# A two-layer graph network on one core: first two steps reordered, spread sums of W2 moved to the adjacency's bank

## The chip, the core and the metric

One core of a Trainium2 chip runs the whole program. The metric is the device time in microseconds, median of the runs shown. Five engines run from queues of their own, each in the order of its program: TensorE (PE, with its weight loads PEld), VectorE (DVE), ScalarE (ACT), GpSimd (POOL), and SyncE (SP), which here only issues transfers. They meet through semaphores alone.

## What is computed

64 graphs of 128 nodes with 256 features. adj is 128 x 128 per graph, about 3% of it (and the diagonal) not zero.

```python
deg = adj.sum(-1); agg = (adj @ x) / max(deg, 1e-6)
x1  = layernorm(x + relu(concat([x, agg]) @ W.T))            # W: 256 x 512
H   = (adj != 0);  w = adj[row 0]
Dn  = 1 / (H @ w);  Be = 1 / H.sum(axis=nodes)
hyper(v, W, b) = Dn * (H @ (Be * (H.T @ (v @ W.T)))) + b
h   = layernorm(relu(hyper(x1, W1, b1)), gamma, beta)         # W1: 512 x 256
out = layernorm(x1 + hyper(h, W2, b2) + x1)                   # W2: 256 x 512
```

## The kernel before, in words

Graphs are taken two at a time: 32 pairs, c = 0 to 31. A program step t holds work of several pairs at once: y and p of pair t, u of pair t, h and q of pair t - 1, f of pair t - 2, the last norm of pair t - 3. `run` calls each engine's `step` for t = 0 to 34, unrolled; nothing plans the order: it is the order written out, and conditions such as `is_step(i, c, 1)` (true in step 1 only) and `later(i, c, 2)` (from step 2 on) set what is different in the first steps. In every wait, `nth` counts how often a semaphore has been raised by then.

Products in float32 are made of three passes of float32r parts: ScalarE rounds a value to its high part (`copy_x_t`, `high_parts`, `copy_u`, `copy_yb`, `high_w2`), VectorE or GpSimd subtracts it to get the low part (`low_part`, `low_parts`, `low_yb`, `low_u`, `low_h`, GpSimd's own `low_part`), and `product` multiplies high by high, high by low and low by high.

The values, in order, per pair:

- `turn_x` (L1037) turns x into `ps_x_t` (bank 2); ScalarE `copy_x_t` (L504), VectorE low part (L625). `y_product` (L1062, 128x512) gives y and its second half yb in banks 3 and 4.
- `turn_adj` (L1053, L1055): H turned with its counts into bank 1, the adjacency over its row sums turned into bank 0. It needs `scale_adj` (ACT, L468), which needs `invert_sums` (DVE). ScalarE copies them (`copy_adj_t` L459 and L460, `scale_edges` L475 and L477, after VectorE's `invert_counts`, L701 and L703), GpSimd takes adj_t's low part (L404).
- `neighbours` (L1062, 128x256 from yb and adj_t) adds p = adj x yb into y. `add_y` (DVE, L758), `gather` (L709), `merge` (L716, L718), `inverse_root` (POOL, L400) and `norm1` (DVE, L768) make x1 of it.
- `edge_products` (L1093) gives G = H Be H^T in bank 5, 0:256. `scale_g` (DVE, L696) multiplies it by dn, spread over the partitions (`dn_wide`). dn comes from `mask_hub` (DVE, L684); for pairs 0 and 1 TensorE spreads it (`spread_dn`, L936) and ScalarE copies it (L522), from pair 2 on SyncE writes it to DRAM and reads it back widened (`store_dn`, `spread_dn` of SyncE; later transfers stand behind it in the queue).
- `move_u` (L1072) gives u = G x1 in bank 5 (all of it), which is why the G of the next pair waits for u's low part (`s_u_t`).
- z = W1 u (L1062, 128x256 from u_t) in banks 6 and 7, two parts each. `relu_h` (ACT, L486, high part L490), `low_h` (DVE, L723), `square_h` (ACT, L494), `sum_squares` (POOL, L303, L305), turned by TensorE (L1172) for the sum over the hidden features.
- q = h W2 (L1158) in banks 6 and 7. Its g = 0 half goes to bank 6, its g = 1 half to bank 7, so that half waits for all four relus. In step 1 it is made in the order `H_ORDER`: high parts 0 and 1 with low parts 0 and 1, then high parts 2 and 3, then low parts 2 and 3, each for both graphs. `scale_q` (DVE, L734), f = G q (L1139), `add_residual` (L745).

gamma and beta are folded into W2 once, in steps 0 and 1: `sum_w2` (PE, L945) gives the column sums of gamma W2 and beta W2 in bank 2, `copy_sums` (ACT, L538, L539) copies them, `spread_sums` (PE, L936 at 26 us) spreads them over the partitions into `ps_w2_sum` and `ps_beta`, `centre_w2` (DVE, L639, four operations) makes w2g of W2 and the first, `copy_beta` (DVE, L646) copies the second, `high_w2` (ACT, L545, four) and the low parts (POOL, L404, four) split w2g. In the kernel before, the two spread sums lie in banks 6 and 7, the banks of z. So z of pair 0 waits for all of the centring and for beta's copy, and q of pair 0 for the four low parts:

```python
if is_step(i, c, 1):
    pe.wait_ge(s_centred, KH)
    pe.wait_ge(s_beta_w2, 1)
pe.wait_ge(s_u_t, nth(i, c - 1))      # then z
...
if is_step(i, c, 1):
    pe.wait_ge(s_w_lo[2], KH)         # then q
```

TensorE's order before: step 0: first y, x of pair 1 turned, vectors, adjacency 0, W2 turned, dn and b2 spread, p(0), G(0), y(1, 0), adjacency 1, y(1, 1), W1 turned, u(0), sums of W2; step 1: G(1), p(1), spread sums, x(2), z(0), adjacency 2, q(0), u(1), squares turned; step 2 begins with y(2).

## Time and profile before

| | us |
|---|---|
| median of 3 runs (lowest, highest) | 426.74 (426.31, 427.95) |
| the profiled execution | 426.65 |
| its span, first to last instruction | 424.9 |
| TensorE busy, share of the span | 411.7, 97% |
| VectorE busy | 380.8, 90% |
| ScalarE busy | 286.1, 67% |
| GpSimd busy | 227.9, 54% |

A timeline row gives the start in us from the start of the span, the duration in us (of all operations merged into the row), the engine, the line and the operation, what it writes and reads, the shape and the count; in brackets stands how long the engine was idle before it and what ended that. Operations of one engine overlap a little, so a row may start up to 0.2 us before the end of the one before. The first two steps end near 36.7 us; each later step takes 12.4 us.

### The profile page before, as it was taken

How to read it: one execution, taken by the hardware profiler on the slowest of the kernel's cores; microseconds unless marked ns; L12 is line 12 of the kernel's file. 1: busy time of each engine (PE TensorE's matmuls, PEld its weight loads, DVE VectorE, ACT ScalarE, POOL GpSimd, SP SyncE). 2: the span in 40 equal slices, each digit the busy share in tenths (PEclk: the TensorE clock that was granted, in tenths of full speed). 3: DMA queues.
4: the chain of work that ended last, by engine and by line, in shares of the span. 5: the costliest groups of instructions: out<-in, count | busy, mean ns of one | idle time of the engine just before them, and what ended most of it. 6: DMA issues, size and time to landing. Idle time of an engine off the chain costs nothing.

```text
span 424.9 us, 9401 instructions
## 1 busy us (share of the span) xinstructions
PE 411.7 (97%) x3015; PEld 382.2 (90%) x3015; DVE 380.8 (90%) x1230; ACT 286.1 (67%) x687; POOL 227.9 (54%) x335
## 2 busy tenths in 40 slices
PE   8979999999999999999999999999999999999992
PEld 7768999999999999999999899999999999999991
DVE  3777899999999999999998999999999999999885
ACT  2756676766777676677767667776766777676572
POOL 1255555455656555565655556555455656544571
PEclk9999999999999999999999999999999999999997
DMA  6431324543234434332345433244443233411002
GB/s 210 138 61 29 50 51 89 87 88 69 59 75 61 88 79 98 61 64 81 60 88 89 84 60 74 68 65 87 89 88 69 64 69 63 63 39 39 26 26 74
DMA packets 44923, 31.05 MB, mean 73 GB/s; under 512 B 6974, under 2 KB 44620, under 8 KB 44876
## 3 DMA queue, kind: packets, MB, share of 16 engines
q1 hardware_dynamic: 43372, 28.89, 34.1%
q10 hardware_dynamic: 1504, 1.57, 1.1%
q8 instruction: 25, 0.41, 0.4%
q14 instruction: 22, 0.18, 0.2%
HBM read 22.03 MB, written 8.42 MB: 72 GB/s over the span
## 4 chain that ended last, share of the span: by engine, by line
PE 94%; DVE 2%; issue 1%; DMA 1%; ACT 1%; POOL 0%; POOLq 0%; DVEq 0%
PE bank L1062 47%; PE bank L1158 22%; PE bank L1072 7%; PE bank L1139 6%; PE bank L1037 3%; PE bank L1093 3%; PE bank L1055 2%; PE bank L1172 2%; PE bank L1053 1%; DMA x_sb<-in_x_dram 1%; PE bank L959 1%; PE bank L912 0%; DVE w2g L639 0%; DVE w1t_low L632 0%; PE bank L997 0%
## 5 line engine op out<-in xcount | busy, mean ns | idle before, releaser
L400 POOL TENSOR_TENSOR rstd<-veps,minus_half 128x2 f32<-128x2 f32 x64 | 45.4, 710 | 107.8 <-DVE veps L718 107.7
L486 ACT ACTIVATE h<-bank,vec_cols 128x256 f32<-128x256 f32 x128 | 53.6, 469 | 45.8 <-PE bank L1062 45.8
L303 POOL TENSOR_TENSOR h_sq<-h_sq 128x256 f32<-128x256 f32 x62 | 44.9, 745 | 49.8 <-ACT h_sq L494 49.8
L1158 PE MATMUL bank<-w2c_high,h_high 128*128 128x258 f32 x256 | 68.4, 294 | 0.0
L1158 PE MATMUL bank<-w2c_low,h_high 128*128 128x258 f32 x256 | 65.6, 283 | 0.0
L723 DVE TENSOR_TENSOR h_low<-h,h_high 128x512 fp32r<-128x512 f32 x64 | 44.4, 694 | 15.2 <-ACT h_high L490 13.4
L1062 PE MATMUL bank<-u_t_high,w1t_high 128*128 128x256 f32 x256 | 50.7, 280 | 2.1 <-issue 2.1
L1062 PE MATMUL bank<-u_t_high,w1t_low 128*128 128x256 f32 x256 | 50.6, 279 | 0.0
L1062 PE MATMUL bank<-u_t_low,w1t_high 128*128 128x256 f32 x256 | 50.5, 279 | 0.0
L515 ACT ACTIVATE yb_high<-bank 128x256 fp32r<-128x256 f32 x64 | 24.6, 384 | 38.4 <-PE bank L1062 34.2
L1158 PEld LDWEIGHTS bank<-w2c_high,h_high 128*128 128x128 f32 x256 | 48.5, 189 | 0.5 <-issue 0.2
L1158 PEld LDWEIGHTS bank<-w2c_low,h_high 128*128 128x128 f32 x256 | 48.3, 189 | 0.0
L709 DVE BATCH_NORM_STATS2 stats<-pre 128x6 f32<-128x256 f32 x128 | 47.6, 413 | 0.0
L1158 PE MATMUL bank<-w2c_high,h_low 128*128 128x258 f32 x256 | 46.2, 283 | 0.0
L449 POOL TENSOR_TENSOR x_b<-x,b_half 128x256 f32<-128x256 f32 x64 | 45.7, 737 | 0.0
L1062 PE MATMUL bank<-wab_high,x_t_high 128*128 128x512 f32 x124 | 41.5, 415 | 0.7 <-DVE x_t_low L625 0.7
L490 ACT ACTIVATE h_high<-h 128x512 fp32r<-128x512 f32 x64 | 40.5, 633 | 2.0
L550 ACT ACTIVATE u_t_high<-bank 128x512 fp32r<-128x512 f32 x32 | 19.2, 601 | 33.1 <-PE bank L1072 33.1
L1062 PEld LDWEIGHTS bank<-u_t_high,w1t_high 128*128 128x128 f32 x256 | 38.9, 188 | 2.3 <-issue 2.3
L1062 PE MATMUL bank<-wab_high,x_t_low 128*128 128x512 f32 x124 | 39.2, 398 | 0.0
L1062 PEld LDWEIGHTS bank<-u_t_high,w1t_low 128*128 128x128 f32 x256 | 38.9, 188 | 0.0
L1062 PEld LDWEIGHTS bank<-u_t_low,w1t_high 128*128 128x128 f32 x256 | 38.9, 188 | 0.0
(118 smaller groups left out, 1116.4 us busy)
## 6 DMA issues: line engine op xcount, KB each, us to landing
x_sb<-in_x_dram SPq DMA_DIRECT2D x31, 256.0 KB, 5.3
out_dram<-out_sb SPq DMA_DIRECT2D x31, 256.0 KB, 5.0
adj_sb<-in_adj_dram SPq DMA_DIRECT2D x30, 128.0 KB, 4.8
hub_sb<-in_adj_dram SPq DMA_DIRECT2D x30, 128.0 KB, 5.5
dn_wide<-dn_rows SPq DMA_DIRECT2D x30, 128.0 KB, 4.1
w_raw<-in_L_gnn_W_dram ACTq DMA_DIRECT2D x2, 512.0 KB, 4.5
w_raw<-in_L_gnn_W_dram SPq DMA_DIRECT2D x4, 128.0 KB, 3.8
dn_rows<-dn SPq DMA_DIRECT2D x30, 1.0 KB, 4.3
```

What stands on the lines that cost most here:

```text
L303: nc.gpsimd.tensor_tensor(h_sq2[:, b], h_sq[:, 2 * b], h_sq[:, 2 * b + 1], ALU.add).then_inc(s_h_sq2, 1)
L400: nc.gpsimd.tensor_tensor(rstd, veps[:, :], minus_half[:, :], ALU.pow).then_inc(s_rstd, 1)
L449: nc.gpsimd.tensor_tensor(x1_b2[:, c % 2, g], x1[:, g], b2_half[:, :], ALU.add)\
L486: nc.scalar.activation(h[:, m], z_part(i, c, m), ACT.Relu, bias=b1_col[:, m:m + 1]).then_inc(s_h, 1)
L490: nc.scalar.activation(h_split[HIGH][:, part], h[:, part], ACT.Copy).then_inc(s_h_hi, 1)
L515: nc.scalar.activation(yb[HIGH][:, g], ps_y[g][:, D:2 * D], ACT.Copy).then_inc(s_yb_hi, 1)
L709: nc.vector.bn_stats(stats[:, g], pre[:, g]).then_inc(s_stats, 1)
L723: nc.vector.tensor_tensor(h_split[LOW][:, part], h[:, part], h_split[HIGH][:, part].bitcast(fp32), ALU.subtract).then_inc(s_h_lo, 1)
L1062: last = mm(dst, left(a, k), right(b, k), start=(n == 0 and k == 0 and not added), stop=(n == len(PASSES) - 1 and k == blocks - 1), skip_g ...
L1072: last = mm(ps_u_t[:, (k * 2 + g) * P:(k * 2 + g + 1) * P], x1[:, g, k * P:(k + 1) * P], g_sb[:, c % 4, g, :], start=True, stop=True)
L1139: mm(ps_f[g], g_sb[:, (c - 2) % 4, g, :], q_sb[:, g, :], start=True, stop=True).then_inc(s_f_ps, 1)
L1158: last = mm(ps_q[g][:, 0:D + 2], h_split[part][:, m, g, :], w2c[other][:, m, :], start=((part, m, other) == (HIGH, 0, HIGH)), stop=((part, ...
```

## The change

Within the first two steps, the order of work changes on four engines, and two tensors in PSUM move.

- `ps_w2_sum` and `ps_beta` go from banks 6 and 7 to the two halves of bank 0, the adjacency's. `spread_sums` waits for the spread dn of both first pairs to be copied out of that bank in place of W1's low parts; z waits for W1's low parts in place of the centring and beta; turning the adjacency of pair 2 waits for the centring and beta. `centre_w2` waits for both spread sums.
- TensorE, step 1: p(1), spread sums, x(2), G(1), in place of G(1), p(1), spread sums, x(2). q(0) waits for each low part of W2 by itself.
- ScalarE: the turned x(1) is copied behind the second yb(0) in place of behind b2. In step 1 the turned x(2) comes ahead of adj_n(2), with two high parts of W2 between them, and the other two high parts come between the two relus of pair 0.
- GpSimd: the inverse root of step 1 comes between low parts 1 and 2 of W2.
- VectorE: low part of x(1) ahead of `invert_counts(0)`; in step 0, `low_u(0)` ahead of `sum_adj(2)`, `mark_edges(3)` ahead of `invert_sums(2)`, and `mask_hub(2)` goes to step 1, behind `copy_beta`; `scale_g(1)` goes from the front of step 1 to behind the first `low_h(0)`, and the low part of x(2) to behind the second.

No operation is added or taken away.

```diff
--- before.py
+++ after.py
@@ -135,7 +135,7 @@
         ps_hub = [bank[n][:, D:2 * D].rearrange("p (g e) -> p g e", g=2) for n in (0, 5)]
         ps_w2 = [bank[6], bank[7]]
         ps_cols = bank[2][:, 0:KD * P].rearrange("p (k v n) -> p k v n", k=KD, v=2)
-        ps_w2_sum, ps_beta = bank[6][:, 0:D], bank[7][:, 0:D]
+        ps_w2_sum, ps_beta = bank[0][:, 0:D], bank[0][:, D:2 * D]
         ps_edges_t = bank[1][:, 0:2 * (P + 2)].rearrange("p (g e) -> p g e", g=2)
         ps_g = bank[5][:, 0:2 * P]
         ps_x_t = bank[2]
@@ -403,6 +403,11 @@
 
                 nc.gpsimd.tensor_tensor(low, full, high.bitcast(fp32), ALU.subtract).then_inc(s_low, 1)
 
+            def low_w2(k):
+
+                pool.wait_ge(s_w_hi[2], k + 1)
+                low_part(w2c[LOW][:, k], w2g[:, k], w2c[HIGH][:, k], s_w_lo[2])
+
             def pick(i, c):
 
                 slot = c % AHEAD
@@ -421,9 +426,11 @@
                     inverse_root(i, c - 2, rstd_h[:, :], veps_h, s_veps_h, s_rstd_h)
                 if is_step(i, c, 1):
                     pick(0, 3)
-                    for k in range(KH):
-                        pool.wait_ge(s_w_hi[2], k + 1)
-                        low_part(w2c[LOW][:, k], w2g[:, k], w2c[HIGH][:, k], s_w_lo[2])
+                    low_w2(0)
+                    low_w2(1)
+                    inverse_root(i, c, rstd1[:, :], veps1, s_veps1, s_rstd1)
+                    low_w2(2)
+                    low_w2(3)
                 if is_last(i, c - 1):
                     pool.wait_ge(s_h, nth(i, c - 1, KH, 1))
                     nc.gpsimd.tensor_tensor(h_sq[:, 0:2], h[:, 0:2], h[:, 0:2], ALU.mult).then_inc(s_last_sq, 1)
@@ -433,7 +440,7 @@
                     inverse_root(i, c - 3, rstd2[:, (c - 3) % 2], veps2, s_veps2, s_rstd2)
                 if live(i, c + 2) and later(i, c, 2):
                     pick(i, c + 2)
-                if live(i, c):
+                if live(i, c) and not is_step(i, c, 1):
                     inverse_root(i, c, rstd1[:, :], veps1, s_veps1, s_rstd1)
                 if is_step(i, c, 0):
                     pick(0, 2)
@@ -538,11 +545,10 @@
                 nc.scalar.activation(sum_cols[:, :, 0], ps_cols[:, :, 0, 0], ACT.Copy, scale=-1.0 / HID).then_inc(s_cols, 1)
                 nc.scalar.activation(sum_cols[:, :, 1], ps_cols[:, :, 1, 0], ACT.Copy).then_inc(s_cols, 1)
 
-            def high_w2():
-
-                for k in range(KH):
-                    act.wait_ge(s_centred, k + 1)
-                    nc.scalar.activation(w2c[HIGH][:, k], w2g[:, k], ACT.Copy).then_inc(s_w_hi[2], 1)
+            def high_w2(k):
+
+                act.wait_ge(s_centred, k + 1)
+                nc.scalar.activation(w2c[HIGH][:, k], w2g[:, k], ACT.Copy).then_inc(s_w_hi[2], 1)
 
             def copy_u(i, c):
 
@@ -554,12 +560,12 @@
                 copy_yb(0, 0, 0)
                 scale_adj(0, 0)
                 copy_yb(0, 0, 1)
+                copy_x_t(0, 1)
                 copy_vectors()
                 copy_adj_t(0, 0)
                 scale_edges(0, 0)
                 copy_dn(0)
                 copy_b2()
-                copy_x_t(0, 1)
                 scale_adj(0, 1)
                 copy_w2()
                 copy_yb(0, 1, 0)
@@ -578,14 +584,18 @@
                     for g in range(2):
                         copy_yb(i, c, g)
                 if is_step(i, c, 1):
+                    copy_x_t(i, 2)
+                    high_w2(0)
+                    high_w2(1)
                     scale_adj(i, 2)
-                    copy_x_t(i, 2)
-                    high_w2()
                 if live(i, c + 1) and later(i, c, 2):
                     copy_x_t(i, c + 1)
                     scale_adj(i, c + 1)
                 if live(i, c - 1):
                     relu_h(i, c - 1, 0)
+                    if is_step(i, c, 1):
+                        high_w2(2)
+                        high_w2(3)
                     relu_h(i, c - 1, 1)
                     if not is_last(i, c - 1):
                         square_h(0)
@@ -635,6 +645,7 @@
             def centre_w2():
 
                 dve.wait_ge(s_sum_ps, 1)
+                dve.wait_ge(s_beta_ps, 1)
                 for k in range(KH):
                     nc.vector.scalar_tensor_tensor(
                         out=w2g[:, k, 0:D], in0=w2t[:, k], scalar=gamma_col[:, k:k + 1], in1=ps_w2_sum,
@@ -773,13 +784,13 @@
                 low_yb(0, 0, 0)
                 mark_edges(0, 1)
                 low_yb(0, 0, 1)
+                low_part(x_t, ps_x_t[:, :], s_x_hi, s_x_t, 2)
                 invert_counts(0, 0)
                 pick_first(1)
                 sum_adj(0, 1)
                 invert_sums(0, 1)
                 mask_hub(0, 1)
                 add_y(0, 0)
-                low_part(x_t, ps_x_t[:, :], s_x_hi, s_x_t, 2)
                 gather(0, 0, pre1, stats1, s_pre1, s_stats1)
                 merge(0, 0, stats1, mv1, veps1, s_mv1, s_veps1)
                 scale_g(0, 0)
@@ -789,11 +800,10 @@
                 invert_counts(0, 1)
                 low_yb(0, 1, 1)
                 low_parts(1, w1t, ps_z)
+                low_u(0, 0)
                 sum_adj(0, 2)
-                low_u(0, 0)
+                mark_edges(0, 3)
                 invert_sums(0, 2)
-                mask_hub(0, 2)
-                mark_edges(0, 3)
 
             def step(i, c):
                 if is_step(i, c, 0):
@@ -817,7 +827,7 @@
                     merge(i, c - 3, stats2, mv2, veps2, s_mv2, s_veps2)
                 if live(i, c + 2) and later(i, c, 2):
                     mark_edges(i, c + 2)
-                if live(i, c):
+                if live(i, c) and later(i, c, 2):
                     scale_g(i, c)
                 if is_step(i, c, 1):
                     centre_w2()
@@ -825,18 +835,23 @@
                     add_y(i, c)
                 if is_step(i, c, 1):
                     copy_beta()
+                    mask_hub(i, 2)
                 if live(i, c):
                     gather(i, c, pre1, stats1, s_pre1, s_stats1)
-                if live(i, c + 1):
+                if live(i, c + 1) and later(i, c, 2):
                     low_part(x_t, ps_x_t[:, :], s_x_hi, s_x_t, nth(i, c + 1))
                 if live(i, c):
                     merge(i, c, stats1, mv1, veps1, s_mv1, s_veps1)
                 if live(i, c - 1):
                     low_h(i, c - 1, 0)
+                if is_step(i, c, 1):
+                    scale_g(i, c)
                 if live(i, c):
                     norm1(i, c)
                 if live(i, c - 1):
                     low_h(i, c - 1, 1)
+                if is_step(i, c, 1):
+                    low_part(x_t, ps_x_t[:, :], s_x_hi, s_x_t, nth(i, c + 1))
                 if live(i, c + 1):
                     invert_counts(i, c + 1)
                 if is_last(i, c - 1):
@@ -948,7 +963,7 @@
 
             def spread_sums():
 
-                pe.wait_ge(s_w_lo[1], KD)
+                pe.wait_ge(s_dn_first, FIRST)
                 pe.wait_ge(s_cols, 2)
                 spread(ps_w2_sum, [sum_cols[:, j, 0:1] for j in range(KD)]).then_inc(s_sum_ps, 1)
                 spread(ps_beta, [sum_cols[:, j, 1:2] for j in range(KD)]).then_inc(s_beta_ps, 1)
@@ -1046,6 +1061,9 @@
                     pe.wait_ge(s_ebe_t, nth(i, c - 1, 2, 1))
                 if later(i, c, 3):
                     pe.wait_ge(s_sq_sum, nth(i, c - 3))
+                if is_step(i, c, 2):
+                    pe.wait_ge(s_centred, KH)
+                    pe.wait_ge(s_beta_w2, 1)
                 if is_step(i, c, 1):
                     pe.wait_ge(s_vec, 1)
                     spread_dn(1)
@@ -1111,17 +1129,18 @@
                         y_product(i, c, g)
                 if live(i, c + 1) and later(i, c, 2):
                     turn_x(i, c + 1)
-                if live(i, c):
+                if live(i, c) and later(i, c, 2):
                     edge_products(i, c)
                     neighbours(i, c)
                 if is_step(i, c, 1):
+                    neighbours(i, 1)
                     spread_sums()
                     turn_x(i, 2)
+                    edge_products(i, 1)
                 if live(i, c - 1):
 
                     if is_step(i, c, 1):
-                        pe.wait_ge(s_centred, KH)
-                        pe.wait_ge(s_beta_w2, 1)
+                        pe.wait_ge(s_w_lo[1], KD)
                     pe.wait_ge(s_u_t, nth(i, c - 1))
                     if later(i, c - 1, 1) and not is_last(i, c - 1):
                         pe.wait_ge(s_q, nth(i, c - 2, 2, 1))
@@ -1141,8 +1160,6 @@
                     turn_adj(i, c + 1)
                 if live(i, c - 1):
 
-                    if is_step(i, c, 1):
-                        pe.wait_ge(s_w_lo[2], KH)
                     for order in LAST_ORDER if is_last(i, c - 1) else H_ORDER:
                         if is_last(i, c) and order is H_ORDER[1]:
                             move_u(i, c)
@@ -1152,6 +1169,8 @@
                             if g == 1 and order in (H_ORDER[0], LAST_ORDER[0]):
                                 pe.wait_ge(s_h, nth(i, c - 1, KH, KH - 1))
                             for part, m in order:
+                                if is_step(i, c, 1) and g == 0 and part == HIGH:
+                                    pe.wait_ge(s_w_lo[2], m + 1)
                                 if g == 0 and m % 2 == 0:
                                     pe.wait_ge((s_h_hi, s_h_lo)[part], nth(i, c - 1, 2, m // 2))
                                 for other in ((HIGH, LOW) if part == HIGH else (HIGH,)):
```

## Rows read from the trace of the kernel before

**Rows 1.** the page, part 4: the chain that ended last, its shares by engine

```profile
PE 94%; DVE 2%; issue 1%; DMA 1%; ACT 1%; POOL 0%; POOLq 0%; DVEq 0%
```

**Rows 2.** timeline of TensorE, 0 to 17 us (start us, us, engine, line, operation)

```profile
11.77 0.66 PE L1037 MATMUL bank<-ident,x_sb 128*128 128x128 f32 x4
...
13.82 0.43 PE L936 MATMUL bank<-ident,dn 128*128 128x128 f32 x2
...
14.69 0.39 PE L1062 MATMUL bank<-yb_high,adj_t_high 128*128 128x256 f32 x1 [0.22 <-POOL adj_t_low L404]
...
15.50 0.61 PE L1093 MATMUL bank<-edges_t,edges_be_t 128*128 128x128 f32 x4
```

**Rows 3.** timeline of TensorE, 15 to 50 us; brackets: idle before, and its releaser

```profile
16.82 0.73 PE L1062 MATMUL bank<-wab_high,x_t_high 128*128 128x512 f32 x2 [0.72 <-DVE x_t_low L625]
...
24.80 0.68 PE L1093 MATMUL bank<-edges_t,edges_be_t 128*128 128x128 f32 x4 [0.80 <-DVE u_t_low L625]
...
26.04 0.60 PE L936 MATMUL bank<-ident,sum_cols 128*128 128x128 f32 x4
26.47 0.60 PE L1037 MATMUL bank<-ident,x_sb 128*128 128x128 f32 x4
29.21 0.48 PE L1062 MATMUL bank<-u_t_high,w1t_high 128*128 128x256 f32 x2 [2.14 <-issue]
...
36.68 0.44 PE L1172 MATMUL bank<-ident,h_sq 128*128 128x128 f32 x2
```

**Rows 4.** timeline of VectorE, 15 to 52 us

```profile
24.97 0.16 DVE L684 SCALAR_TENSOR_TENSOR dn<-sums,recips 128x2 f32<-128x2 f32 x1
...
26.45 1.66 DVE L639 SCALAR_TENSOR_TENSOR w2g<-w2t,vec_cols,bank 128x256 f32<-128x256 f32 x4 [0.51 <-PE bank L936]
...
28.69 0.41 DVE L646 COPY beta_w<-bank 128x256 f32<-128x256 f32 x1
29.02 0.74 DVE L709 BATCH_NORM_STATS2 stats<-pre 128x6 f32<-128x256 f32 x2
...
41.14 0.41 DVE L696 TENSOR_TENSOR g_sb<-bank,dn_wide 128x256 f32<-128x256 f32 x1
```

**Rows 5.** timeline of ScalarE, 0 to 17 us

```profile
15.12 0.61 ACT L504 ACTIVATE x_t_high<-bank 128x512 fp32r<-128x512 f32 x1
```

**Rows 6.** timeline of VectorE, 0 to 17 us

```profile
13.35 0.42 DVE L652 TENSOR_TENSOR adj_sb<-edges,bank 128x256 f32<-128x256 bf16 x1
...
16.09 0.68 DVE L625 TENSOR_TENSOR x_t_low<-bank,x_t_high 128x512 fp32r<-128x512 f32 x1
```

**Rows 7.** timeline of ScalarE, 15 to 52 us

```profile
27.60 1.33 ACT L545 ACTIVATE w2c_high<-w2g 128x258 fp32r<-128x258 f32 x4
30.89 0.84 ACT L486 ACTIVATE h<-bank,vec_cols 128x256 f32<-128x256 f32 x2 [1.96 <-PE bank L1062]
...
32.30 0.83 ACT L486 ACTIVATE h<-bank,vec_cols 128x256 f32<-128x256 f32 x2
...
33.70 1.14 ACT L494 ACTIVATE h_sq<-h 128x512 f32<-128x512 f32 x2
```

**Rows 8.** timeline of GpSimd, 15 to 52 us

```profile
28.09 2.82 POOL L404 TENSOR_TENSOR w2c_low<-w2g,w2c_high 128x258 fp32r<-128x258 f32 x4 [1.89 <-ACT w2c_high L545]
...
34.39 1.43 POOL L303 TENSOR_TENSOR h_sq<-h_sq 128x256 f32<-128x256 f32 x2 [2.67 <-ACT h_sq L494]
```

**Rows 9.** timelines of GpSimd and VectorE where both work at once

```profile
50.23 0.74 POOL L404 TENSOR_TENSOR adj_t_low<-adj_t,adj_t_high 128x256 fp32r<-128x256 f32 x1
...
50.54 0.44 DVE L684 SCALAR_TENSOR_TENSOR dn<-sums,recips 128x2 f32<-128x2 f32 x1
...
230.35 1.16 POOL L400 TENSOR_TENSOR rstd<-veps,minus_half 128x2 f32<-128x2 f32 x1 [1.99 <-DVE veps L718]
...
230.27 0.69 DVE L723 TENSOR_TENSOR h_low<-h,h_high 128x512 fp32r<-128x512 f32 x1
```

**Rows 10.** the page, part 6: DMA issues, KB each, us to landing

```profile
dn_wide<-dn_rows SPq DMA_DIRECT2D x30, 128.0 KB, 4.1
```

## The prediction

> **What bounds the kernel.** I read the page first: the chain that ended last is TensorE for 94% [rows 1], so a change pays only by what it takes out of TensorE's idle time, or adds to it. Then the timeline of TensorE. Behind the turning of the squares at 36.68 [rows 3], where step 2 begins, and until the drain I find no idle time in it; its order there is untouched by the change. Between 14 and 37 us, the stretch that the change rearranges, four rows carry idle time: 0.22 us before the first p product [rows 2], 0.72 before the y product of pair 1, 0.80 before the G product of pair 1, and 2.14 before the first z product [rows 3]. Together 3.88 us. That is the ceiling of the gain, 0.9% of the span. The last of them is called "issue" in the row, but the code names it: z waits for s_centred and s_beta_w2, and the copy of beta ends at 28.69 + 0.41 = 29.10, 0.11 us ahead of the z product at 29.21 [rows 3, 4].
>
> **Part 1: turned x of pair 1 copied sooner.** TensorE has turned this x by 11.77 + 0.66 = 12.43 us [rows 2], yet ScalarE copies it at 15.12, behind eight other operations [rows 5], and VectorE takes the low part at 16.09, for 0.68 us, behind add_y of pair 0 [rows 6]. That low part ends the 0.72 us wait. In the new order the copy runs at about 12.46 and the low part at 13.10 to 13.78. It does not come free. On VectorE it stands ahead of invert_counts and of pick_first(1), which started at 13.35 and now starts near 13.97; TensorE's spread_dn(0) waits for that pick and stood at 13.82 [rows 2, 6]. It goes to 14.43, 0.6 us later, the spread of b2 goes with it, and the first p product, which had waited 0.22 us for something else, starts at about 14.95 where it was 14.69: 0.26 us lost. ScalarE's edge scaling, dn and b2 copies move by about 0.5 us, since the counts they need come 0.6 later; b2_half is then there at 15.80, and the G product goes from 15.50 to 15.84. G occupies TensorE for 0.43 us: G and p of pair 1 take 1.24 from 24.80 to 26.04, p of pair 0 takes 0.81 of that from 14.69 to 15.50 [rows 2, 3]. So y of pair 1 starts at 16.28 (15.84 + 0.43) in place of 16.82: **0.54 us** gained; I keep 0.35 to 0.6 for the range, since this rests on three handovers of 0.03 to 0.1 us. The vectors' copy moves back by 0.3 us too, and with it turn_w2, but that ends at 14.1, ahead of the pick. From 16.82 to 24.00 TensorE runs without a gap, so the 0.54 us arrives whole at the end of sum_w2.
>
> **Part 2: p ahead of G, sums in bank 0, the waits for centring behind z.** G of pair 1 writes the bank in which u lies and waits for u's low part (0.80 us); p does not. TensorE's queue gets to this place at 24.00 less the 0.15 us by which neighbouring groups overlap, less 0.54, so at 23.3. Then p and G take 1.24 us together, the spread of the sums 0.43 (26.04 to 26.47), turning x(2) another 0.43 [rows 3]. Nothing in this list now waits: adj_t's low part and yb have been ready for over 0.5 us, the sums' columns come 0.4 us ahead of the spread, and u's and W1's low parts are done at about 24.1 and 23.0. The z product starts at **25.4**, 3.8 us sooner than 29.21. The spreading of beta is now waited for by the first centring as well: the first half of the spread took 26.45 - 26.04 = 0.41 us to reach VectorE, both halves 0.64 [rows 3, 4]. That delays centring by 0.2 us; behind it VectorE has add_y, beta and the statistics queued. Turning the adjacency of pair 2 now waits for centring and beta: done by 27.3, needed at 28.3. No cost.
>
> **Part 3: what is late next.** z is 3.8 us sooner, the step's end is not. Work ScalarE's queue: the first relu comes 30.89 - 29.21 = 1.68 us behind z, at 27.1. The turned x(2), two high parts of W2 and adj_n lie before it and end near 26.9, so they are covered. From first to second relu it is 1.41 us, to which the change adds two high parts at 0.33 us (four took 1.33): second relu at 29.15, squares 1.40 us later at 30.55. From the start of the squares to the turning of their sum, 36.68 - 33.70 = 2.98 us of squares, GpSimd's sums and handover, and this turning stands directly ahead of step 2 on TensorE: 33.53, against 36.68, would be 3.15 us gained [rows 3, 7]. TensorE itself gets there sooner: the g = 1 half of q waits for all four relus (30.0), has 2.16 us of products left, then move_u 0.89, so 33.1.
>
> **Part 4: GpSimd beside VectorE.** GpSimd now has 1/rstd between the low parts of W2, and runs the last two (0.70 us each, four took 2.82 [rows 8]) just when VectorE takes the low parts of h. The trace shows what such overlap costs: dn, with both inputs in SBUF, started at 50.54 and ended at 50.98, as the GpSimd operation of 50.23 did, though it takes 0.16 alone (24.97); and at 230.35 a GpSimd rstd took 1.16 instead of 0.70 us when h_low had started 0.08 ahead of it [rows 4, 9]. Placed here: centring starts at 24.75, add_y, beta and the statistics follow in the 2.57 us of 26.45 to 29.02, so the statistics start near 27.5 (mask_hub(2), now in between, waits out a low part of W2) [rows 4], veps is out at 28.7. The first h_low starts at 28.64, once h_high is there, and rstd1 at 28.8 meets just the case of 230.35: it ends at 29.9, the last two low parts of W2 at 30.6 and 31.26. The second h_low (30.67) waits for that end, GpSimd's first sum of squares for h_low, to 31.75. As from 34.39 to 36.68 (2.29 us) [rows 3, 8], the turning of the squares comes at 31.75 + 2.29 = 34.04. **Gain 2.64 us.** The low part (HIGH, 3) is due on TensorE at 31.0 and comes 0.35 later, inside the 0.5 us that TensorE would wait at the squares anyway.
>
> The Trainium skill, "SBUF — State Buffer", section "SBUF: two separate sides", states this as an exclusive lock between GpSimd and any VectorE operation with two SBUF inputs or in a two-port mode, held for the whole instruction; for two inputs the trace agrees (0.44 for 0.16, 1.16 for 0.70). Without any such lock the sum would be 3.15, with it 2.64.
>
> **Sum.** The profiled execution took 426.65 us around a span of 424.9, and stands 0.09 below the median 426.74. 426.65 - 2.64 = 424.0; I predict **424.0 us**.
>
> **Rivals.** A, the forecast: 2.3 to 3.0 us off, 423.7 to 424.4; chance 0.50. For it the two rows of blocked operations and the dense queue behind them.
>
> B, the ports miss each other: if veps comes 0.1 us ahead of h_low, GpSimd's rstd goes first and the sums follow ScalarE without delay. 426.65 - 3.15 = 423.5; 0.20. For it: the two starts are computed 0.16 us apart.
>
> C, norm1 is caught too. norm1(1), two one-input operations of SBUF, is released by rstd1 at 29.95, just behind the start of a low part of W2. No row shows norm1 beside a running GpSimd operation. If it waits as dn did, it and the last low part of W2 take turns, x1 is ready at 32.0, h_low and the squares' sums come behind, the turning at 34.75: gain 1.9, 424.7; 0.20. The page named above, with "VectorE: DVE Perf Modes", section "The perf-mode tier table", would have a float32 tensor_scalar from SBUF in a two-port mode and so blocked.
>
> D, given back earlier: part 1 yields nothing, because pick, dn, b2 copy and G chain up by 0.5 us more than I have, and the inserted high parts of W2 wait for the later centring. Gain 0.5 to 1.5, about 425.6; 0.06.
>
> E, slower: mask_hub(2) goes from 24.97 to about 27.4, and its dn must come back widened, 4.1 us to landing [rows 10], and go out before that, for which I take the same, before scale_g(2), which stood at 41.14 [rows 4] and would be at 38.5. 27.5 + 8.2 + 1.4 for three issues ahead on SyncE's queue is 37.1, 1.4 us in time. VectorE's queue would stand still from 38.5 on; slower than before by more than 2 us if the trip took beyond 15 us. 429; 0.04.
>
> **Chances and range.** This kernel can tell about 0.5%, 2.1 us, from no change: faster means below 424.6. A and B lie there, C on the border's other side (a fifth of it may fall below, as may a tenth of A above): faster 0.69, same 0.27, slower 0.04. For 8 in 10 I take in B and C with the bounds of part 1 (0.2 us each way): 423.1 to 425.2.
>
> **What would show it.** TensorE: y of pair 1 at 16.2 to 16.5; no wait before z, which starts near 25.4; a wait of about 0.5 us at the turning of the squares (L1172 of before) near 34.0; step 2's y 2.6 us sooner and no new idle behind. GpSimd: rstd1 with 1.1 us, or 0.7 (B). VectorE: norm1 at 0.41 us each, or longer (C). Wrong would be: z waiting for anything, scale_g(2) waiting for a DMA, or step 2 starting 2.6 us sooner with TensorE idle again in step 3.

## Result and profile after

The changed kernel takes **423.95 us** (423.53 to 424.11, 4 runs), the kernel before 426.59 (426.31 to 427.95, 4 runs): ratio 0.993, 95% interval 0.9908 to 0.9953. The forecast was 424.0 in 423.1 to 425.2. The profiled execution took 424.07 us, its span is 422.3. One of the four executions of the kernel before, the one of 427.95, lies 1.2 us above the next; the experiments show why.

The page, parts 1 and 4, of the changed kernel; the chain answers to [rows 1]:

```profile
PE 411.9 (98%) x3015; PEld 382.2 (91%) x3015; DVE 381.8 (90%) x1230; ACT 286.3 (68%) x687; POOL 229.1 (54%) x335
...
PE 94%; DVE 3%; DMA 1%; issue 1%; POOL 1%; ACT 0%; POOLq 0%; DVEq 0%
```

TensorE is as busy as before, 411.9 us against 411.7: no work went away, idle time did. Its timeline, 11 to 40 us, answers to [rows 2, 3] (lines after L400 have moved: y, p and z products are L1080, G is L1111, q is L1177, u is L1090, the turning of the squares L1191):

```profile
11.67 0.66 PE L1052 MATMUL bank<-ident,x_sb 128*128 128x128 f32 x4
...
13.08 1.09 PE L927 MATMUL bank<-ident,w_raw 128*128 128x128 f32 x8 [0.16 <-ACT vec_cols L535]
14.34 0.43 PE L951 MATMUL bank<-ident,dn 128*128 128x128 f32 x2 [0.16 <-DVE adj_sb L663]
...
15.85 0.68 PE L1111 MATMUL bank<-edges_t,edges_be_t 128*128 128x128 f32 x4 [0.16 <-issue]
16.29 0.71 PE L1080 MATMUL bank<-wab_high,x_t_high 128*128 128x512 f32 x2
...
25.21 0.48 PE L1080 MATMUL bank<-u_t_high,w1t_high 128*128 128x256 f32 x2
...
28.55 0.36 PE L1177 MATMUL bank<-w2c_high,h_high 128*128 128x258 f32 x1
...
29.80 0.39 PE L1177 MATMUL bank<-w2c_high,h_high 128*128 128x258 f32 x1
...
31.32 0.39 PE L1177 MATMUL bank<-w2c_high,h_high 128*128 128x258 f32 x1 [0.25 <-POOL w2c_low L404]
...
32.62 0.74 PE L1177 MATMUL bank<-w2c_high,h_low 128*128 128x258 f32 x4 [0.31 <-DVE h_low L734]
33.20 1.05 PE L1090 MATMUL bank<-g_sb,x 128*128 128x128 f32 x8
34.09 0.38 PE L1191 MATMUL bank<-ident,h_sq 128*128 128x128 f32 x2
34.23 0.71 PE L1080 MATMUL bank<-wab_high,x_t_high 128*128 128x512 f32 x2
```

y of pair 1 waits no more for x, G not for u, and z (25.21) for nothing. What is left is small: three idle pieces of 0.16 us ahead of y of pair 1, and in q two of 0.25 and 0.31. The wait of 2.14 us and those of 0.80 and 0.72 are gone. Of the waits of TensorE over the whole span (us in total, times, longest), three lines; the first is in the drain and was there before:

```profile
PE bank L1199 <- DVE q_sb L745: 1.5, 1, 1.5
...
PE bank L1177 <- DVE h_low L734: 0.3, 1, 0.3
...
PE bank L1177 <- POOL w2c_low L404: 0.2, 1, 0.2
```

The other engines of the changed kernel, where they answer to [rows 4, 7, 8]. First VectorE's timeline:

```profile
13.86 0.42 DVE L663 TENSOR_TENSOR adj_sb<-edges,bank 128x256 f32<-128x256 bf16 x1
...
24.69 1.66 DVE L650 SCALAR_TENSOR_TENSOR w2g<-w2t,vec_cols,bank 128x256 f32<-128x256 f32 x4
...
27.26 0.23 DVE L695 SCALAR_TENSOR_TENSOR dn<-sums,recips 128x2 f32<-128x2 f32 x1
...
28.55 0.69 DVE L734 TENSOR_TENSOR h_low<-h,h_high 128x512 fp32r<-128x512 f32 x1
...
29.84 1.57 DVE L779 TENSOR_SCALAR x<-pre,mv,rstd 128x256 f32<-128x256 f32 x2 [0.27 <-POOL rstd L400]
31.34 1.23 DVE L734 TENSOR_TENSOR h_low<-h,h_high 128x512 fp32r<-128x512 f32 x1
...
38.49 0.42 DVE L707 TENSOR_TENSOR g_sb<-bank,dn_wide 128x256 f32<-128x256 f32 x1
```

GpSimd's timeline:

```profile
26.03 1.45 POOL L404 TENSOR_TENSOR w2c_low<-w2g,w2c_high 128x258 fp32r<-128x258 f32 x2 [0.93 <-ACT w2c_high L551]
28.72 1.08 POOL L400 TENSOR_TENSOR rstd<-veps,minus_half 128x2 f32<-128x2 f32 x1 [1.25 <-DVE veps L729]
29.77 1.49 POOL L404 TENSOR_TENSOR w2c_low<-w2g,w2c_high 128x258 fp32r<-128x258 f32 x2
31.22 1.93 POOL L303 TENSOR_TENSOR h_sq<-h_sq 128x256 f32<-128x256 f32 x2
33.23 0.73 POOL L305 TENSOR_TENSOR h_sq<-h_sq 128x256 f32<-128x256 f32 x1
```

And ScalarE's:

```profile
26.90 0.84 ACT L493 ACTIVATE h<-bank,vec_cols 128x256 f32<-128x256 f32 x2
...
28.93 0.82 ACT L493 ACTIVATE h<-bank,vec_cols 128x256 f32<-128x256 f32 x2
...
30.32 1.14 ACT L501 ACTIVATE h_sq<-h 128x512 f32<-128x512 f32 x2
```

The start of y(1) differs by up to 0.3 us between executions of kernels with the same work before it. So the stretches are compared from start to start on TensorE, in us:

| kernel | x(1) turned to y(1) | y(1) to z | z to q | q to u(1) | u(1) to y(2) | y(1) to y(2) |
|---|---|---|---|---|---|---|
| before | 5.05 | 12.39 | 3.33 | 3.14 | 1.19 | 20.05 |
| after | 4.62 | 8.92 | 3.34 | 4.65 | 1.03 | 17.94 |
| after, second profile | 4.62 | 8.94 | 3.34 | 4.64 | 1.03 | 17.95 |

From x(1) to y(2) the change saves 25.10 - 22.56 = 2.54 us. Part 1 gives 0.43, the stretch from y(1) to z 3.47, u(1) to y(2) 0.16, and q hands back 1.51: its products last 4.65 us where they lasted 3.14. Most of that, 1.24 us, lies in the half of q for the second graph, which ran from 33.52 to 35.68 before and runs from 29.80 to 33.20 now. The rows of the kernel before:

```profile
33.52 0.28 PE L1158 MATMUL bank<-w2c_high,h_high 128*128 128x258 f32 x1
...
35.68 1.05 PE L1072 MATMUL bank<-g_sb,x 128*128 128x128 f32 x8
```

From y(2) to the end of the span nothing changed: 388.07 us, and 388.03 before. Two profiles of the changed kernel agree within 0.02 us, so the experiments below are read in the same way.

### The profile page after: what moved, and what is told of

It is laid out like the page before. It is cut to its first block, busy times and chain, and to the rows that moved or that the text cites. A ratio compares the mean times of both kernels' runs of the same rounds, so it can differ in the third digit from the quotient of the medians.

```text
span 422.3 us, 9403 instructions
## 1 busy us (share of the span) xinstructions
PE 411.9 (98%) x3015; PEld 382.2 (91%) x3015; DVE 381.8 (90%) x1230; ACT 286.3 (68%) x687; POOL 229.1 (54%) x335
## 3 DMA queue, kind: packets, MB, share of 16 engines
q10 hardware_dynamic: 1504, 1.57, 1.1%
## 4 chain that ended last, share of the span: by engine, by line
PE 94%; DVE 3%; DMA 1%; issue 1%; POOL 1%; ACT 0%; POOLq 0%; DVEq 0%
PE bank L1080 46%; PE bank L1177 21%; PE bank L1090 7%; PE bank L1158 6%; PE bank L1052 3%; PE bank L1111 3%; PE bank L1191 2%; PE bank L1073 2%; DMA x_sb<-in_x_dram 1%; PE bank L1071 1%; PE bank L974 1%; PE bank L927 1%; PE bank L960 0%; POOL rstd L400 0%; DVE x L779 0%
## 5 line engine op out<-in xcount | busy, mean ns | idle before, releaser
L400 POOL TENSOR_TENSOR rstd<-veps,minus_half 128x2 f32<-128x2 f32 x64 | 45.9, 717 | 108.5 <-DVE veps L729 108.5
L1177 PE MATMUL bank<-w2c_high,h_high 128*128 128x258 f32 x256 | 68.7, 295 | 0.3 <-POOL w2c_low L404 0.2
L1177 PE MATMUL bank<-w2c_low,h_high 128*128 128x258 f32 x256 | 65.7, 283 | 0.0
L1080 PE MATMUL bank<-u_t_high,w1t_high 128*128 128x256 f32 x256 | 50.7, 280 | 0.0
L1080 PE MATMUL bank<-u_t_high,w1t_low 128*128 128x256 f32 x256 | 50.6, 279 | 0.0
L1080 PE MATMUL bank<-u_t_low,w1t_high 128*128 128x256 f32 x256 | 50.5, 279 | 0.0
L1177 PEld LDWEIGHTS bank<-w2c_high,h_high 128*128 128x128 f32 x256 | 48.5, 189 | 1.2 <-POOL w2c_low L404 0.5
L1177 PEld LDWEIGHTS bank<-w2c_low,h_high 128*128 128x128 f32 x256 | 48.3, 189 | 0.0
L1177 PE MATMUL bank<-w2c_high,h_low 128*128 128x258 f32 x256 | 46.3, 283 | 0.3 <-DVE h_low L734 0.3
L1080 PE MATMUL bank<-wab_high,x_t_high 128*128 128x512 f32 x124 | 41.4, 415 | 0.0
L1080 PE MATMUL bank<-wab_high,x_t_low 128*128 128x512 f32 x124 | 39.2, 398 | 0.0
L1080 PEld LDWEIGHTS bank<-u_t_high,w1t_low 128*128 128x128 f32 x256 | 38.9, 188 | 0.0
L1080 PEld LDWEIGHTS bank<-u_t_low,w1t_high 128*128 128x128 f32 x256 | 38.9, 188 | 0.0
L1080 PEld LDWEIGHTS bank<-u_t_high,w1t_high 128*128 128x128 f32 x256 | 38.9, 188 | 0.0
```

The source lines that it names most:

```text
L400: nc.gpsimd.tensor_tensor(rstd, veps[:, :], minus_half[:, :], ALU.pow).then_inc(s_rstd, 1)
L1080: last = mm(dst, left(a, k), right(b, k), start=(n == 0 and k == 0 and not added), stop=(n == len(PASSES) - 1 and k == blocks - 1), skip_g ...
L1177: last = mm(ps_q[g][:, 0:D + 2], h_split[part][:, m, g, :], w2c[other][:, m, :], start=((part, m, other) == (HIGH, 0, HIGH)), stop=((part, ...
```

## Experiments

### Part 1 alone

Kernel before, with the turned x(1) copied sooner; run twice. The profiled execution of the first run took 1055.48 us, with TensorE busy for 1045.0 us over the same 3015 instructions although its granted clock reads 1.00 throughout. No run explains it, and it is left out of what follows.

```diff
                 copy_yb(0, 0, 1)
+                copy_x_t(0, 1)
                 copy_vectors()
...
                 copy_b2()
-                copy_x_t(0, 1)
...
                 low_yb(0, 0, 1)
+                low_part(x_t, ps_x_t[:, :], s_x_hi, s_x_t, 2)
                 invert_counts(0, 0)
...
                 add_y(0, 0)
-                low_part(x_t, ps_x_t[:, :], s_x_hi, s_x_t, 2)
```

> The kernel before with part 1 alone: turned x of pair 1 copied behind the second yb(0), its low part ahead of invert_counts(0). Theory (the 0.54 us of part 1 travel whole through sums of W2, spread sums, centring to z): first y of pair 1 at 16.3 us, first z at 28.6 to 28.7, first y of pair 2 at 36.3 (36.87 in the kernel before), time 0.5 to 0.6 us less. Rival (the wait moves on: u's low part or the centring swallows it): y at 16.3, but z at 29.2, y of pair 2 at 36.9, time unchanged.

> The kernel before with part 1 alone, as in part1_alone, whose profiled execution ran at less than half speed and shows no order of waits. Theory: counted from the first y of pair 1, which comes 0.5 us sooner than before, the stretch to the first y of pair 2 stays 20.05 us (36.87 - 16.82), so time falls by 0.5 to 0.6 us. Rival: the stretch grows by 0.5 us and the time stays.

x(1) to y(1) took 4.62 us (5.05 before): 0.43 us, in the place of 0.54. y(1) to z stayed: 12.34. But behind z came something that neither the theory nor the rival had expected. TensorE's timeline of the second run:

```profile
28.66 0.47 PE L1062 MATMUL bank<-u_t_high,w1t_high 128*128 128x256 f32 x2 [2.14 <-issue]
...
29.21 0.63 PE L1062 MATMUL bank<-u_t_high,w1t_low 128*128 128x256 f32 x2
...
33.36 0.36 PE L1158 MATMUL bank<-w2c_high,h_high 128*128 128x258 f32 x1
```

And its table of stretches of 1 us: length, busy time of PE, PEld, DVE, ACT, POOL in turn, then the granted clock (the column before the last two, which are DMA's share and GB/s):

```profile
28.00:29.00 1.00, 0.34 (x3) 0.37 (x4) 1.00 (x4) 0.38 (x2) 1.00 (x3) 1.00 0.33 49
29.00:30.00 1.00, 1.00 (x8) 1.00 (x7) 0.96 (x4) 0.00 (x0) 1.00 (x2) 0.60 0.74 73
...
31.00:32.00 1.00, 1.00 (x7) 1.00 (x7) 0.00 (x0) 0.84 (x2) 0.17 (x1) 0.50 0.67 85
...
33.00:34.00 1.00, 1.00 (x12) 0.96 (x11) 1.00 (x3) 0.71 (x2) 0.00 (x0) 1.00 0.00 0
```

TensorE had idled for 2.14 us. Just behind z's start, at 29.2 us, the granted clock fell from 1.00 to 0.50, that is from 2.4 to 1.2 GHz; it was back at 32.6, and in between the pairs of products of z took 0.63 us instead of 0.40. z to q took 4.70 us instead of 3.33: **1.37 us**. The times show how often. This kernel took 425.85 to 426.25 us in seven executions and 427.05 to 427.70 in twelve; the kernel before, on the same chips, 426.22 to 426.72 in 13 and 427.65 to 428.12 in 21. Two groups, and none between. The mean granted clock of each execution is on record as well and tells the same groups apart: 0.994 to 0.996 in the lower group of either kernel, 0.990 to 0.993 in the upper. Between the lower groups (means 426.03 and 426.48) part 1 is worth 0.45 us. On each chip of the experiments the median of the kernel before lies in its upper group (427.69, 427.68, 428.03), so a ratio to it, below, holds some 0.3% that is the clock's for a kernel that shows the lower group alone.

### Throwaway products in the wait

```diff
                     spread_sums()
                     turn_x(i, 2)
+                    keep_warm(8)
```

> The kernel before with eight throwaway products of 128x128 (about 0.22 us each, 1.8 us) in TensorE's wait of 2.1 us ahead of the first z; their result is not read. Clock theory (the 2.1 us without work let the granted clock fall to 1.2 GHz in some executions, behind z's start, as in the profiled execution of part1_again, which costs 1.3 us): no execution at 427.6 us or above, all within 426.2 to 426.8; granted clock 1.00 from 28 to 33 us; first y of pair 2 still 20.0 to 20.1 us behind the first y of pair 1. Rival (the two groups of times of the kernel before, 426.5 and 427.7 us, come from elsewhere): both groups stay.

> The kernel before with part 1 alone and the same eight throwaway products ahead of the first z. Theory: 0.5 us below before_warm, 425.7 to 426.3 us in every execution; first y of pair 2 20.0 to 20.1 us behind the first y of pair 1. Rival (part 1 brings nothing, the groups of times hid that): as before_warm.

> The changed kernel, beside these two on one chip. Clock theory: one group of times only, 423.5 to 424.2 us, 2.5 us below before_warm and 2.0 us below part1_warm. Rival (the clock falls here as well, in the waits inside q): a second group 0.5 to 1.3 us above.

| kernel, same chip | executions | us |
|---|---|---|
| before | 23 | 8 in 426.37 to 426.87, 15 in 427.97 to 428.44 |
| before, with products in the wait | 12 | 426.26 to 426.93 |
| part 1, with products in the wait | 12 | 11 in 426.02 to 426.44, one 427.46 |
| after | 6 | 423.89 to 424.23 |

TensorE's timeline of the kernel before with the products:

```profile
26.96 1.95 PE L981 MATMUL bank<-ones_sq 128*128 128x128 f32 x16
29.26 0.47 PE L1062 MATMUL bank<-u_t_high,w1t_high 128*128 128x256 f32 x2 [0.35 <-issue]
```

The products fill 1.95 of the 2.1 us. z starts where it did, y(1) to y(2) is 20.06 us, and the upper group is gone: 0 of 12 against 15 of 23. So the upper group is the clock behind the 2.1 us without work. The one execution of part 1 at 427.46 is something else: its mean granted clock is 0.996, as high as any, and it is left unexplained. The median of the kernel before is 428.03 on this chip and 426.54 with work that nobody reads: ratio 0.9974 (0.9963 to 0.9986). Part 1 brings 426.54 - 426.24 = 0.3 us here, where 0.5 was expected; between the stretches it is again 0.43. And the changed kernel, which has no such wait, is 0.9916 (0.9899 to 0.9934) of the kernel before: of the 4.0 us between the medians 2.5 are saved waiting (426.54 - 424.03), and the rest is the clock, in the executions where it fell.

### Spread sums back in the banks of z

```diff
-        ps_w2_sum, ps_beta = bank[0][:, 0:D], bank[0][:, D:2 * D]
+        ps_w2_sum, ps_beta = bank[6][:, 0:D], bank[7][:, 0:D]
...
                     if is_step(i, c, 1):
-                        pe.wait_ge(s_w_lo[1], KD)
+                        pe.wait_ge(s_centred, KH)
+                        pe.wait_ge(s_beta_w2, 1)
                     pe.wait_ge(s_u_t, nth(i, c - 1))
```

The spread waits for W1's low parts again, and turning the adjacency for nothing new.

> The changed kernel with the spread sums back in banks 6 and 7 and z again behind the centring and beta; all other orders as in the changed kernel. Theory (the move to bank 0 carries most of the gain): z waits for beta's copy and starts at 27.4 to 27.5 in place of 25.2; ScalarE's two relus with two high parts of W2 between them then end the step; first y of pair 2 at 35.4 to 35.9 in place of 34.23, time 1.2 to 1.7 us more than the changed kernel. Rival (the step's end hangs on ScalarE and GpSimd, whose order is unchanged, and not on z): y of pair 2 at 34.2 to 34.6, time within 0.3 us.

TensorE's timeline of this kernel:

```profile
27.26 0.48 PE L1077 MATMUL bank<-u_t_high,w1t_high 128*128 128x256 f32 x2 [1.99 <-issue]
```

z at 27.26 with 1.99 us of idle time; y(1) to y(2) 19.56, 1.62 more than in the changed kernel. The median is 425.61 us, 1.66 above the changed kernel: the theory's 1.2 to 1.7. Its ratio to before is 0.997 (0.9954 to 0.9986). The two groups are back too: five executions in 425.35 to 425.69 with a mean granted clock of 0.993 to 0.995, two at 426.52 and 427.01 with 0.991 and 0.990. So the move to bank 0 carries 1.6 us and takes the clock's risk away.

### G ahead of p again

```diff
                 if is_step(i, c, 1):
+                    edge_products(i, 1)
                     neighbours(i, 1)
                     spread_sums()
                     turn_x(i, 2)
-                    edge_products(i, 1)
```

> The changed kernel with G of pair 1 ahead of p again. Theory: u's low part is taken ahead of the sums of the adjacency now and ends at 23.5, so G at the front waits only 0.3 to 0.4 us; z at 25.6, y of pair 2 at 34.5 to 34.6; 0.3 to 0.4 us more than the changed kernel. Rival 1 (the wait of 0.8 us of the kernel before comes back whole): y of pair 2 at 35.0. Rival 2 (slack behind z swallows it, since q waits for ScalarE and GpSimd): y of pair 2 at 34.2 to 34.3, no change.

TensorE's timeline of this kernel, at G:

```profile
23.43 0.68 PE L1111 MATMUL bank<-edges_t,edges_be_t 128*128 128x128 f32 x4 [0.21 <-DVE u_t_low L635]
```

And VectorE's, at the centring of W2:

```profile
25.39 1.66 DVE L650 SCALAR_TENSOR_TENSOR w2g<-w2t,vec_cols,bank 128x256 f32<-128x256 f32 x4 [1.02 <-PE bank L951]
```

Median 424.63, y(1) to y(2) 18.85: **0.91 us** more, where I had 0.3 to 0.4. The bracket ahead of G says 0.21 us, but counted from start to start G begins 7.36 us behind y(1), where p began 6.89 behind it, and this 0.47 is what z comes later. The rest is not in that wait: G with its wait stands ahead of the spread sums as well, so the centring starts 9.32 us behind y(1) (25.39 - 16.07), where it was 8.40 (24.69 - 16.29), and ScalarE's relus and VectorE's norm1 come later with it. From z to q it is 0.27 us more, from q to u(1) 0.18. So about half of what this order is worth seems to be that the spread sums come sooner; no run moves G and the spread sums apart to show it.

### The last two low parts of W2 cut to two columns

```diff
             def low_w2(k):
                 pool.wait_ge(s_w_hi[2], k + 1)
-                low_part(w2c[LOW][:, k], w2g[:, k], w2c[HIGH][:, k], s_w_lo[2])
+                pool.wait_ge(s_zero, 1)
+                cols = slice(0, D + 2) if k < 2 else slice(D, D + 2)
+                low_part(w2c[LOW][:, k, cols], w2g[:, k, cols], w2c[HIGH][:, k, cols], s_w_lo[2])
```

The columns left out are set to zero once, at the start, so part of W2's low parts is missing from the result.

> The changed kernel with the last two low parts of W2 made for 2 of 258 columns only; the other columns of these two parts are zero, set by one GpSimd memset ahead of all work. It leaves out a part of W2's low half. Theory (VectorE waits out GpSimd's operations on SBUF): the two norm1 of pair 1 take 0.41 us each in place of 0.83, the second h_low 0.69 in place of 1.23, q of pair 0 waits only for the second relu, and y of pair 2 starts at 33.5 to 33.7 in place of 34.23: 0.5 to 0.7 us less. Rival (norm1 is slow for another reason and q's waits come from ScalarE's late high parts): norm1 stays at 0.83, only the 0.4 us wait for the last low part goes, and most of it is lost again in the wait for h_low: y of pair 2 at 34.0 to 34.2.

GpSimd's timeline of this kernel:

```profile
29.59 0.35 POOL L407 TENSOR_TENSOR w2c_low<-w2g,w2c_high 128x2 fp32r<-128x2 f32 x2
30.81 1.48 POOL L303 TENSOR_TENSOR h_sq<-h_sq 128x256 f32<-128x256 f32 x2 [0.88 <-ACT h_sq L506]
```

And VectorE's:

```profile
29.65 0.75 DVE L784 TENSOR_SCALAR x<-pre,mv,rstd 128x256 f32<-128x256 f32 x2 [0.27 <-POOL rstd L403]
30.32 0.68 DVE L739 TENSOR_TENSOR h_low<-h,h_high 128x512 fp32r<-128x512 f32 x1
```

With GpSimd's last low parts at 0.35 us for both, the two norm1 take 0.75 us in place of 1.57, the second h_low 0.68 in place of 1.23, and the first two sums of squares 1.48 in place of 1.93. y(1) to y(2) is 17.26, 0.68 us less, and q to u(1) 3.53 where it was 4.65. The median is 423.54, 0.4 below: this kernel, with its setting to zero, spends 2.1 us outside its span in each execution, the others 1.8. That norm1 is slow because of GpSimd's work beside it is shown: it has one tensor and two scalars as input, all in SBUF, and it is held up too.

### 1/rstd behind all four low parts

```diff
                     low_w2(1)
-                    inverse_root(i, c, rstd1[:, :], veps1, s_veps1, s_rstd1)
                     low_w2(2)
                     low_w2(3)
+                    inverse_root(i, c, rstd1[:, :], veps1, s_veps1, s_rstd1)
```

> The changed kernel with GpSimd's inverse root of step 1 behind all four low parts of W2, as before the change; ScalarE's order as in the changed kernel. Theory (the last two high parts are ready at 28.7 and 29.0, while GpSimd is idle from 27.5): the low parts run 28.8 to 30.2, rstd1 comes at 30.9 in place of 29.8, norm1 and the second h_low follow 1 us later; y of pair 2 at 34.3 to 34.9, that is 0.1 to 0.7 us more than the changed kernel. Rival (the wait for the last low part, 0.4 us, is what counts): y of pair 2 at 33.8 to 34.1.

GpSimd's timeline of this kernel:

```profile
28.81 1.75 POOL L404 TENSOR_TENSOR w2c_low<-w2g,w2c_high 128x258 fp32r<-128x258 f32 x2 [1.31 <-ACT w2c_high L551]
30.52 0.71 POOL L400 TENSOR_TENSOR rstd<-veps,minus_half 128x2 f32<-128x2 f32 x1
```

And VectorE's:

```profile
31.27 1.55 DVE L779 TENSOR_SCALAR x<-pre,mv,rstd 128x256 f32<-128x256 f32 x2 [1.67 <-POOL rstd L400]
```

norm1 begins at 31.27 and still meets GpSimd (1.55 us for two), now at the sums of squares. y(1) to y(2) is 18.78, 0.84 more (0.7 at most expected); the median is 424.56 us. Putting 1/rstd between the low parts is worth that, given that ScalarE hands over the last two high parts late.

### All high parts ahead of the first relu

```diff
                     high_w2(1)
                     scale_adj(i, 2)
+                    high_w2(2)
+                    high_w2(3)
...
                     relu_h(i, c - 1, 0)
-                    if is_step(i, c, 1):
-                        high_w2(2)
-                        high_w2(3)
                     relu_h(i, c - 1, 1)
```

with 1/rstd behind the low parts on GpSimd, as above; the second kernel also takes scale_g(1) on VectorE ahead of the first h_low.

> The changed kernel with all four high parts of W2 ahead of the first relu, and GpSimd's inverse root behind all four low parts. Theory (the port that GpSimd and VectorE share, taken by the last two low parts, costs the changed kernel its last 0.7 us): the low parts are over at 28.9, before the low parts of h and norm1; norm1 takes 0.41 us each; the first relu is 0.5 us later, the second stands where it stood (28.9), and y of pair 2 starts at 33.4 to 33.7 in place of 34.23; time 0.5 to 0.8 us less than the changed kernel. Rival (the relus are the chain): the first relu's delay of 0.5 us goes on to q and the squares, y of pair 2 at 34.3 to 34.7.

> As high_first, with G of pair 1 scaled ahead of the first low part of h. Theory: VectorE fills its wait for h_high with it, norm1 comes 0.3 us sooner; y of pair 2 as in high_first or up to 0.2 us sooner, since the sums of squares (2.98 us behind the second relu's high part) set the end. Rival: h_low is 0.1 to 0.3 us later and q with it, y of pair 2 up to 0.3 us later than in high_first.

GpSimd's timeline of the second of these kernels:

```profile
25.75 2.85 POOL L404 TENSOR_TENSOR w2c_low<-w2g,w2c_high 128x258 fp32r<-128x258 f32 x4 [0.92 <-ACT w2c_high L551]
28.71 0.71 POOL L400 TENSOR_TENSOR rstd<-veps,minus_half 128x2 f32<-128x2 f32 x1
```

And VectorE's:

```profile
28.88 0.68 DVE L733 TENSOR_TENSOR h_low<-h,h_high 128x512 fp32r<-128x512 f32 x1
29.48 0.72 DVE L778 TENSOR_SCALAR x<-pre,mv,rstd 128x256 f32<-128x256 f32 x2
30.13 0.68 DVE L733 TENSOR_TENSOR h_low<-h,h_high 128x512 fp32r<-128x512 f32 x1
```

GpSimd's low parts end at 28.6, ahead of h_low and norm1 on VectorE: norm1 takes 0.72 us for two, h_low 0.68 each. The medians are 423.36 and **423.12 us**, ratios to before 0.9905 (0.9889 to 0.9920) and 0.9897 (0.9881 to 0.9914). Without scale_g moved, h_low starts 0.11 us ahead of 1/rstd and that takes 1.16 us once more, as in [rows 9]; moved, it takes 0.71. y(1) to y(2) is 17.56 and 17.17 us, 0.38 and 0.77 less than in the changed kernel. I had expected 0.5 to 0.8 of the first and at most 0.2 more of the second; the later relu does cost, q starts 0.44 us later behind z (3.78). No execution of the second kernel (422.75 to 423.15) is as slow as the fastest of the changed kernel's ten (423.53): this version beats both.

The stretches of the experiments:

| kernel | y(1), us | y(1) to z | z to q | q to u(1) | u(1) to y(2) | y(1) to y(2) |
|---|---|---|---|---|---|---|
| part 1 alone (clock at 0.50 in z) | 16.32 | 12.34 | 4.70 | 3.09 | 1.43 | 21.56 |
| before, products in the wait | 16.89 | 12.37 | 3.34 | 3.14 | 1.21 | 20.06 |
| sums back | 16.09 | 11.17 | 3.35 | 3.50 | 1.54 | 19.56 |
| G first | 16.07 | 9.39 | 3.61 | 4.83 | 1.03 | 18.85 |
| low parts cut | 16.08 | 8.93 | 3.34 | 3.53 | 1.47 | 17.26 |
| root last | 16.31 | 8.93 | 3.34 | 5.49 | 1.03 | 18.78 |
| high parts first | 16.15 | 8.92 | 3.78 | 3.16 | 1.70 | 17.56 |
| and scale_g first | 16.00 | 8.94 | 3.78 | 3.40 | 1.05 | 17.17 |

## Why the prediction came out right, and where it did not

**The bound.** Right: the gain is idle time of TensorE between 14 and 37 us, and the later steps carry it whole (388.03 and 388.07 us). But 3.88 us was no ceiling. A bracket counts from the shown end of the operation before, and those overlap: behind the turning of x(2), which takes 0.43 us, z stood 2.31 us late where the bracket says 2.14 [rows 3]. Before q hands back its 1.51 us, 4.05 were gained.

**Part 1**: 0.54 forecast, 0.43 measured, within the range given. The pick was forecast at 13.97 and measured at 13.86. But three waits of 0.16 us show: turning W2 for the vectors, dn's spread for the pick, and one ahead of G, which the row calls "issue" and which by the code is b2. y stood at 16.29 (16.28 forecast) only because this execution was 0.10 us ahead at x(1), 11.67 against 11.77. That turn_w2 costs nothing was right in effect: the pick came later still.

**Part 2**: z 9.1 us behind y(1) forecast (16.28 to 25.4), 8.92 measured. Centring at 24.75 forecast, 24.69 measured. The wait of 2.14 us that this step takes away was worth more than its length: 36 of 57 executions of the kernel before in the experiments lie in the upper group, with the lower clock. I had put no price on that, since the profiled execution of before, from which the sum starts, shows a granted clock of 1.00 behind this wait.

**Part 3**: the second relu at 28.93 (29.15 forecast), squares at 30.32 (30.55). Right that z's gain would not reach the end of the step whole. Wrong is the path of TensorE, which this part put at the squares at 33.1, well ahead of GpSimd. The half of q for the second graph was given 2.16 us of products; it took 3.40 (29.80 to 33.20), as it waited for the last low parts of W2 (31.32) and for the second h_low (32.62). With u(1), 0.89 us, TensorE came to the squares at 34.09 with no idle time ahead of them.

**Part 4**, the term that failed in its mechanism and held in its size. 1/rstd beside h_low took 1.08 us (1.16 was the row), and the last low part ended at 31.27 (31.26). The step said that norm1 goes its way, that the second h_low goes ahead of GpSimd's first sum of squares, and that TensorE then waits about 0.5 us at the turning of the squares. All three are wrong. norm1 took 0.83 us for each graph instead of 0.41, and each ended 0.15 us behind the low part of W2 that ran beside it, which is rival C's mechanism. So the second h_low started at 31.34 instead of 30.67, behind the start of GpSimd's first sum (31.22, 0.79 us), and ended at 32.57 instead of 31.75. The idle time sits in q, and TensorE, not GpSimd, ends the step: GpSimd's last sum had ended at 33.96, TensorE turned the squares at 34.09. I had 34.04.

Two errors cancel in this sum. h_low ended 0.82 us later than forecast; but with one sum of squares already done beside it, the turning came 1.52 us behind that end and not 2.29, which is 0.77 less. That the term held within 0.05 us is luck, and so is the part of the total that rests on it: two paths that the forecast kept 0.9 us apart arrived together. Rival C had priced the same mechanism at 34.75. It had h_low end at 32.46, nearly where it did, but it too let h_low go ahead of both sums.

With the low parts cut, the same stretch is 0.68 us shorter. That is the price of the last two low parts alone, for 1/rstd still took 1.08 us there; part 4 had 0.51 for both.

**Rivals.** B (423.5) did not come: h_low started 0.17 us ahead of 1/rstd, as computed. E: dn of pair 2 at 27.26, scale_g(2) at 38.49, the forecast 38.5, with no wait. D did not come.

The Trainium skill, "SBUF — State Buffer", section "SBUF: two separate sides", has VectorE's two-port modes under the same lock as two inputs. That norm1 is held up agrees (0.83 beside GpSimd; two in 0.75 when GpSimd had its low parts cut), and the forecast gave this less weight than the rows of two inputs. That norm1 runs in such a mode no run shows: alone it takes 0.41 us for 128x256, and the tensor_scalar of L672, for 128x256 too, 0.28. That the lock is held for the whole instruction the last item below does not bear out. The Trainium skill's "TensorE: Matmul & The Clock Gate", section "What's actually happening", says that the clock follows how busy TensorE has lately been; the row of 0.50 behind the 2.14 us agrees.

## What to carry to other kernels

Once TensorE's queue is clear of waits, look at the engines that hold each other up: an operation moved on GpSimd is priced by what VectorE does in the same microsecond, and the cheapest place for it here was before VectorE's burst of operations, not inside it. A wait of TensorE of some 2 us (2.14 and 1.99 us here) cost more than itself in part of the executions; where it cannot be removed, products that nobody reads were worth 0.26% here. And look at every execution's time, not only at the profiled one: the two groups showed what the profile of the kernel before did not. Last, a total that comes out right does not show that its terms did.

## What the runs showed of the hardware that I had not expected

- In the one profile that shows it, the granted clock fell 0.5 us after TensorE had resumed work, not in the wait, and stayed at 0.50 from 29.2 to 32.6 us. By the times and mean clocks it fell only in part of the executions of one and the same kernel: 36 of 57 of the kernel before. With 1.95 us of products in the 2.1 us, 0 of 12.
- VectorE's norm1, with one input and its two scalars in SBUF, is held up by a running GpSimd operation: two took 1.57 us in the changed kernel, 0.75 with GpSimd's operations cut short.
- Not every GpSimd operation holds VectorE up for as long as it is shown: in the kernel with the high parts and scale_g first, 1/rstd, on 128x2 elements, ran from 28.71 to 29.42, and h_low, with two inputs, started at 28.88 inside it and took 0.68 us, as alone.
